# A quad's row maxima turned by one product of 48 columns, and sent as 48 rows of 256 bytes

## The diff under test

The four products of a quad, each turning 12 columns (three parts of four heads) for one block of 128 queries, become one product that turns 48 columns. The parts are laid out for that as part, head, block. The result has 48 partitions of 128 elements in place of 12 of 512; the copy and the row buffer take that shape, and the DMA reads 48 rows of 256 bytes. The bytes sent stay 12 KB.

```diff
-        maxpart = ph.two("maxpart", [P, TB, 12], BF16)
-        maxrow = ph.two("maxrow", [12, N], BF16)
+        maxpart = ph.two("maxpart", [P, 3, 4, TB], BF16)
+        maxrow = ph.two("maxrow", [12 * TB, P], BF16)
...
-                    rm, pt = rowmax[par][:, :, 4 * q:4 * q + 4], maxpart[q % 2]
+                    rm, mr = rowmax[par][:, :, 4 * q:4 * q + 4], maxrest[:, :, :]
+                    pt = [maxpart[q % 2][:, c, :, :].rearrange("p j i -> p i j") for c in range(3)]
...
-                    nc.gpsimd.tensor_copy(pt[:, :, 0:4], rm).then_inc(s_part, 1)
+                    nc.gpsimd.tensor_copy(pt[0], rm).then_inc(s_part, 1)
...
-                    for i in range(TB):
-                        last = nc.tensor.matmul(s_bank[slot % RING_BANKS][0:12, i * P:(i + 1) * P], maxpart[q % 2][:, i, :], ident16[:, :],
-                                                start=True, stop=True)
-                    last.then_inc(s_mt, 1)
+                    nc.tensor.matmul(s_bank[slot % RING_BANKS][0:12 * TB, 0:P], maxpart[q % 2][:, :, :, :].rearrange("p c j i -> p (c j i)"), ident16[:, :],
+                                     start=True, stop=True).then_inc(s_mt, 1)
...
-                    nc.scalar.activation(maxrow[q % 2][:, :], s_bank[turn_slot(q) % RING_BANKS][0:12, :], ACT.Copy).then_inc(s_mc, 1)
+                    nc.scalar.activation(maxrow[q % 2][:, :], s_bank[turn_slot(q) % RING_BANKS][0:12 * TB, 0:P], ACT.Copy).then_inc(s_mc, 1)
...
-                    act.dma_start(qs[par][SROWS:MROWS, 4 * q:4 * q + 4, :], maxrow[q % 2][:, :]).then_inc(s_mrow[q % 2], 16)
+                    act.dma_start(qs[par][SROWS:MROWS, 4 * q:4 * q + 4, :].rearrange("c j (i t) -> c (j i) t", t=P), maxrow[q % 2][:, :]).then_inc(s_mrow[q % 2], 16)
```

More of the change, by code:

```diff
@@ L964, in parts @@
                     wait_apart(ph, pool, s_max, nth * UNITS + (q + 1) * QUNITS)
-                    nc.gpsimd.tensor_copy(pt[:, :, 0:4], rm).then_inc(s_part, 1)
+                    nc.gpsimd.tensor_copy(pt[0], rm).then_inc(s_part, 1)
                     pool.wait_ge(s_part, done * 4 + 1)
-                    nc.gpsimd.tensor_tensor(maxrest[:, :, :], rm, pt[:, :, 0:4], ALU.subtract).then_inc(s_part, 1)
+                    nc.gpsimd.tensor_tensor(mr, rm, pt[0], ALU.subtract).then_inc(s_part, 1)
                     wait_apart(ph, pool, s_part, done * 4 + 2)
-                    nc.gpsimd.tensor_copy(pt[:, :, 4:8], maxrest[:, :, :]).then_inc(s_part, 1)
+                    nc.gpsimd.tensor_copy(pt[1], mr).then_inc(s_part, 1)
                     pool.wait_ge(s_part, done * 4 + 3)
-                    nc.gpsimd.tensor_tensor(pt[:, :, 8:12], maxrest[:, :, :], pt[:, :, 4:8], ALU.subtract).then_inc(s_part, 1)
+                    nc.gpsimd.tensor_tensor(pt[2], mr, pt[1], ALU.subtract).then_inc(s_part, 1)
                 def batch(it, par, nth, first=False, left=2):
```

## The program it belongs to

```python
def attention(xn, kv, mask):                     # cut to what the three have in common
    q, k, v = heads(xn @ Wq), heads(kv @ Wk), heads(kv @ Wv)
    scores = einsum('bhld,bhsd->bhls', q, k)     # 8 x 16 x 512 x 512
    scores = where(mask, -inf, scores)           # causal, by key, or none
    attn = softmax(scores)                       # exp(s - max of the row) / sum
    return merge(einsum('bhls,bhsd->bhld', attn, v)) @ Wo

x = x + attn0(layernorm(x)); x = x + attn1(layernorm(x), ctx)
x = x + experts(layernorm(x)); x = x + retention(layernorm(x))
x = x + attn2(layernorm(x), ctx); x = x + ternary_linear(x)
```

## Baseline

| what | value |
|---|---|
| time, median of 3 runs | 2627.8 us |
| profiled execution, its time | 2629.13 us |
| profiled execution, its span | 2627.4 us |
| TensorE busy (matmul) | 2293.3 us, 87% |
| VectorE, ScalarE, GpSimd busy | 58%, 49%, 29% |
| turning products L1067 | 384, each 128x128 out, median 219 ns |
| copies L1191 | 96, 12x512, median 587 ns |
| issue of the row DMA L1196 | 96, 12 KB each, median 729 ns on the ScalarE queue |
| row DMA in the chain that ended last | 1% of the span; pieces of 11.06, 8.21, 8.10 and 8.35 us |

### Its profile

The page is one execution under the profiler, slowest core; times in us unless marked ns, Lnnn a source line. Parts: engine busy times, 40 slices in busy tenths (PEclk is TensorE's granted clock), DMA queues, the critical chain, the costliest instruction groups (busy, mean ns, idle before and its releaser), DMA issues. The chain is left out here.

```text
span 2627.4 us, 40832 instructions
## 1 busy us (share of the span) xinstructions
PE 2293.3 (87%) x12468; PEld 1206.4 (46%) x12469; DVE 1512.0 (58%) x4167; ACT 1283.5 (49%) x1986; POOL 749.7 (29%) x902
## 2 busy tenths in 40 slices
PE   7978989978799999999709999598996989999975
PEld 3433444455423333334609999365664632222233
DVE  6765767627467777773510000345554568888856
ACT  4745655525536666664103333122322647777755
POOL 5540212214532322322040000264443441222220
PEclk9978999989889999999859999798997979999987
DMA  4746566434954544533645555210001784665332
GB/s 132 194 144 130 132 164 135 116 108 164 314 107 106 122 121 117 131 92 115 221 166 178 180 180 180 87 47 2 1 1 38 233 261 92 137 148 125 102 115 72
DMA packets 219006, 342.10 MB, mean 130 GB/s; under 512 B 42052, under 2 KB 141892, under 8 KB 209476
## 3 DMA queue, kind: packets, MB, share of 16 engines
q1 hardware_dynamic: 186804, 272.61, 38.6%
q10 hardware_dynamic: 28944, 58.86, 6.7%
q0 software_dynamic: 3072, 8.39, 1.0%
HBM read 226.02 MB, written 111.80 MB: 129 GB/s over the span
## 5 line engine op out<-in xcount | busy, mean ns | idle before, releaser
L1176 ACT ACTIVATE core_probs<-core_t 128x1024 f32<-128x1024 f32 (+3 forms) x768 | 684.8, 916 | 417.7 <-PE core_t L1097 186.0
L1055 PE MATMUL core_s<-core_ks,core_qs 96*128 96x512 bf16 (+3 forms) x1536 | 511.8, 373 | 47.0 <-DVE core_rowmax L1241 34.0
L1094 PE MATMUL core_t<-core_qs,core_ks 99*128 99x512 bf16 (+3 forms) x1536 | 484.8, 361 | 23.6 <-DMA core_qs<-core_maxrow 22.6
L1241 DVE CUSTOM_DVE_ANT_0 core_scratch<-core_s,core_add_q 128x512 f32<-128x512 f32 x512 | 341.9, 690 | 147.4 <-PE core_s L1055 136.5
L1081 PE MATMUL core_o<-core_probs,core_vs 128*32 128x512 f32 (+3 forms) x3072 | 371.9, 556 | 1.0 <-ACT core_probs L1176 0.9
L1055 PEld LDWEIGHTS core_s<-core_ks,core_qs 96*128 96x128 bf16 x1536 | 147.1, 99 | 476.8 <-DVE core_rowmax L1241 236.1
L1244 DVE TENSOR_REDUCE core_rowmax<-core_s 128x1 f32<-128x512 f32 x512 | 324.9, 682 | 54.7 <-PE core_s L1055 54.4
L1241 DVE CUSTOM_DVE_ANT_0 core_scratch<-core_s,core_ahead_q 128x128 f32<-128x128 f32 (+3 forms) x512 | 235.7, 487 | 109.3 <-PE core_s L1055 101.4
L965 POOL CAST core_maxpart<-core_rowmax 128x16 bf16<-128x16 f32 x96 | 19.0, 198 | 824.1 <-issue 800.8
L1094 PEld LDWEIGHTS core_t<-core_qs,core_ks 99*128 99x128 bf16 x1536 | 147.8, 99 | 152.3 <-DMA core_qs<-core_maxrow 26.8
L1798 DVE TENSOR_TENSOR moe_y<-moe_bank,moe_b 128x256 f32<-128x256 f32 x39 | 16.5, 424 | 323.2 <-PE moe_bank L1739 323.2
(11 more groups left out here) (232 smaller groups left out, 3201.1 us busy)
## 6 DMA issues: line engine op xcount, KB each, us to landing
moe_w1t<-in_moe_w ACTq DMA_DIRECT2D x39, 1024.0 KB, 5.0
qk_split<-proj_parts SPq DMA_DIRECT2D x96, 384.0 KB, 4.7
v_heads<-proj_v SPq DMA_DIRECT2D x24, 1024.0 KB, 7.9
core_vs<-v_heads SPq DMA_DIRECT2D x24, 1024.0 KB, 10.6
core_over<-attn_recips SPq DMA_DIRECT2D x96, 256.0 KB
attn_turned<-core_turned SPq DMA_DIRECT2D x96, 256.0 KB, 7.5
core_qs<-qk_split SPq DMA_DIRECT2D x48, 384.0 KB, 5.4
core_ks<-qk_split SPq DMA_DIRECT2D x48, 384.0 KB, 8.1
```

The costliest lines, as they stand in the source:

```text
L1055: nc.tensor.matmul(s_bank[slot_of(u) % RING_BANKS][:, 0:n], qs[par][0:SROWS, h, i * P:(i + 1) * P], ks[par][0:SROWS, h, 0:n], start=True, ...
L1094: last = nc.tensor.matmul(out, ks[par][0:MROWS, h, kt * P:(kt + 1) * P], qs[par][0:MROWS, h, c0:N], start=True, stop=not masked)
L1176: nc.scalar.activation(probs[s % 2][:, 2 * pair:2 * pair + 2, c0:N], t_bank[pair][:, :, c0:N], ACT.Exp, scale=scale).then_inc(s_exp[pair], 1)
L1241: nc.vector.tensor_tensor_reduce(out=scratch[slot_of(u) % RING_BANKS][:, 0:n], in0=bank[:, 0:n], in1=add, scale=1.0, scalar=-3.0e38, op0=A ...
```

## Forecast, written ahead of the run

TensorE was taken to set the pace in the three core stages. The single product was to save 14 us, with the DMA's earlier start and slower way about cancelling, giving 2613 us, range 2600 to 2628 us.

## On the chip

The edit cost 0.51% of the run time.

The changed kernel took 2641.92 us (median of 12 runs, 2636.06 to 2650.81), the kernel before 2628.94 us in its 12 (2618.47 to 2638.08). The ratio is 1.0051, with a 95% interval of 1.0037 to 1.0064: slower by half a per cent, about 13 us. The profiled execution took 2646.52 us with a span of 2644.8 us, 17.4 us above the span before.

What follows compares the result with a forecast made beforehand.

Steps and rivals of the forecast that it cites:

- the term for the DMA: Row DMA in the core stages: four times the pieces at a quarter of the size cost some tenths of a microsecond more.
- the earlier start: Core stages: ScalarE's copy, from 0.59 to an estimated 0.3 us, lets the row DMA start up to 0.4 us sooner.
- The way to the other side: Core row DMA: small pieces queue behind large loads; 26 waits each grow 1.9 us, 49 us, to 2663 us; slower: 0.09.
- The idle time of 49.3 us in 26 cases: Core stages: TensorE was taken to wait for the row DMA 26 times, 49.3 us in all, mean 1.9 us.
- the landing time itself: Row DMA: landing, 8 us and more, is far above what 12 KB need; mostly waiting behind the large loads.
- The gain of the product: Core stages: one product for four saves TensorE 0.17 us a turn, 16 us over 96 turns, counted as 14 us.

## Looking back

### Why the prediction was wrong

Forecast was 2613 us, in a range of 2600 to 2628 us, with 9% for slower; it came out 2641.92 us against 2628.94 us.

Each of the three attentions, causal, masked and plain, has a stage "core" of eight batches of four quads (four heads each); each quad sends one row of maxima, and the turned scores wait for it.

**The main cause.** The row of maxima goes from SBUF to SBUF in 48 pieces of 256 bytes in place of 12 of 1024, while bulk loads are under way. It lands later, and TensorE, which sets the pace, stands and waits for it. With nothing but these pieces put into the kernel before, it took 2647.13 us, 0.69% more (interval 0.47 to 0.90%), and TensorE's weight load waited 39.4 us for the row, as it does in the changed kernel (38.4 us). In three kernels with 12 pieces it waited 20.6 to 26.8 us. With 96 pieces it took 1.82% more, with a wait of 55.6 us. With the loads of the query and key stacks cut to an eighth of their bytes, 48 pieces and 12 took the same time within what was measured (2594.55 and 2597.17 us).

**The step that failed** is the term for the DMA: "some tenths of a microsecond more in its way, which about cancels the earlier start". It was mis-sized. In the plain core the row sent beside the loads, that of the second quad, was complete 8.29 us after its issue, where it was 7.24 us before (mean of six batches): 1.05 us more. In the causal core the same row took 9.01 us in place of 7.93 us, 1.1 us more. The first of its pieces starts no later than before, 6.69 against 6.65 us in the plain core; but the pieces, once begun, take 1.60 us and not 0.59 us. Against this stood an earlier start of 0.15 us in the masked core, 0.22 us in the plain one and 0.36 us in the causal one (medians from the turn to the issue), where up to 0.4 us was forecast. In the masked core the copy's 0.33 us don't count, since the DMA's issue stands behind an exponential which waits there for TensorE, not for the copy.

**Why a microsecond matters there.** The kernel before stood at the edge. In the plain core the row was due some 8 us after its issue and was seen to land at 8.1 to 8.35 us: six waits, 3.6 us in all. What comes on top of the landing time is added to the wait for the most part, once in a batch; with the change these are seven waits, 9.2 us in all. In the masked core the same row also lands later, at 7.10 in place of 6.28 us, but a quad there takes 15.2 us and not 11.8 us, so the row isn't waited for at all, and this stage got faster.

**The way to the other side** that the prediction named was that small pieces each wait their turn behind the large loads, and it priced this at 49 us, 2663 us in all. It was this mechanism, priced by a misread row. The idle time of 49.3 us in 26 cases counts the same pause for the weight load and for the matmul behind it; it was 26.8 us in 14 cases. The forecast 49 us of loss would have needed each of 26 pauses to grow by 1.9 us; together they grew by 11.6 us. The mistake was the chance it got, since no row showed that pieces in the way of bulk loads are free. What the prediction said of the landing time itself held, that 12 KB need far less by themselves: rows of the kernel before that went out while little else moved were complete after 1.6 us.

**The gain of the product** held in mechanism and came out smaller than forecast. Forecast were 0.17 us for each turn and 14 us in all. The masked core gives back 0.15 us for each, 4.5 us over 30. In the plain core it gives nothing: without a row wait, a quad takes 11.77 us before (issues at 2240.56 and 2252.33) and 11.76 us after (2254.53 and 2266.29). What holds it there was not tested. With 12 whole rows sent, and product, copy and layout changed, the kernel took 2616.9 us, 0.27% less than before (interval 0.07 to 0.46%), about 7 us and half of the forecast. In these ten runs TensorE's mean granted clock was 0.9247, in the 13 of the kernel before beside them 0.9265; that is some 4 us of clock, so a part of the gain may be lost there. It isn't shown.

**Where TensorE's clock comes in.** In the causal core it is granted at full level (2.4 GHz) while the engine works, and at half (1.2 GHz) for a while from a wait for the row on. These windows of the changed kernel lie around a wait that ended at 307.8 us (columns: us, busy time of PE, weight load, VectorE, ScalarE and GpSimd, PEclk, DMA share, GB/s):

```profile
302.00:306.00 4.00, 2.37 (x25) 1.07 (x21) 2.85 (x13) 0.77 (x2) 0.22 (x1) 1.00 1.00 193
306.00:310.00 4.00, 2.17 (x9) 1.16 (x10) 0.62 (x4) 0.88 (x1) 0.67 (x3) 0.67 0.74 249
310.00:314.00 4.00, 4.00 (x23) 1.76 (x22) 1.90 (x10) 2.75 (x5) 1.27 (x1) 0.50 0.18 62
314.00:318.00 4.00, 3.90 (x32) 1.49 (x31) 2.29 (x11) 1.92 (x3) 0.00 (x0) 0.98 0.34 115
```

The busy share falls first, then the clock, and in the third window TensorE is busy throughout at half the clock. Summed over the causal core (one less the granted clock, from its first turn to the first product of the output stage), this costs 21.2 us before and 34.9 us after: 13.7 us more, as much as the stage is longer. The waits add 6.1 us, and what takes 6.1 us off again is put down to the product by what is left over, not by a run. With the pieces alone the stage is 9.0 us longer, of which 3.3 us are clock and 6.3 us waits, and nothing is taken off. So the clock term is not settled by the pieces: with the pieces alone, at the same waits in this stage (29.4 us against 29.2 us), it was 24.5 us, and with whole rows and shorter waits (19.7 us) 31.2 us. The profile of the changed kernel shows it at its high end. What all the runs fix is the ratio, and there pieces and product make up 0.42 of the 0.51%.

### What to carry to other kernels

A small transfer on a path with a deadline is priced by its landing time beside the largest transfers that run with it, not by its bytes or its issue. Sent as 48 pieces and not as 12, the same 12 KB kept an issue of some 730 ns and cost 0.69%; sent while little else moved they were complete after 1.6 to 1.8 us either way. Before a layout is changed to save work on an engine, count the pieces in which the result leaves, and look in the chain of waits for how far the transfer is from its deadline. When copy and send stand in an in-order queue with other work between them, a faster copy need not send sooner: 0.33 us off the copy brought the send of the masked core forward by 0.15 us; look at what the send starts with. And don't add the idle time of the weight load to that of the matmul behind it.

### What the runs showed of the hardware that was not expected

The packets of the ScalarE queue in the plain core, changed kernel, with the number of sends (queue: packets, MB, share of the engines):

```profile
q10 hardware_dynamic: 1581, 0.38, 0.5%
...
core_qs<-core_maxrow ACTq DMA_DIRECT2D x31, 12.0 KB
```

That is 51 for each send, 48 pieces and 3 more; before they were 465 for 31 sends, 15 each, again 3 more. The 3 stay where the pieces go from 12 to 48, as the 3 partitions of the destination do. The Trainium skill, page "DMA: Bandwidth & Descriptors", section "Why a DMA increments its semaphore by 16 and not by 1", says that each participating DMA engine ends with a write to the semaphore, and that their number is the largest up to 16 that divides the slowest dimension of both sides. With a destination of 3 rows that makes three engines. The three extra packets agree with it. By that rule each of the three took 4 pieces before and takes 16 now (an estimate; the trace doesn't tell on which engines they ran).

How the pieces go beside a load can be seen in their times. In the row issued at 2217.71 us they start three at a time, about 0.1 us apart, for 1.4 us; meanwhile the load queue (q1) moves packets of 2048 bytes, by their size those of the values' load, of a median of 88 ns. A piece of 256 bytes takes 18 ns and one of 1024 bytes 46 ns. If each piece waits for one such packet, 16 pieces in turn take an estimated 1.7 us and 4 take 0.54 us, from these durations; measured were 1.60 and 0.59 us. So it is the number of turns that counts. The Trainium skill, page "DMA: Bandwidth & Descriptors", section "Queues, rings and completion order", says that each DMA engine takes turns between the queues it has work for, a packet at a time. The start times of the pieces agree with it. The runs leave the larger part open, the 6.7 us before the first piece, which are the same for 12 pieces and for 48. In this row the packets of 8192 bytes, by their size those of the query and key stacks, were over before it started. The 6.7 us fall to 4.3 and 4.5 us with the query and key loads at an eighth of their bytes, so they hang on the loads; on what in them was not tested.
